# Attention in half-steps: other places for gate spreads, scale loads and the consumers of side products

**Profile.** One profiled execution on the slowest core, in us unless ns is written; L12 is line 12 of the kernel. 1 busy time (PEld: TensorE's weight loads), 2 busy tenths in 40 slices (PEclk: granted clock), 3 DMA queues, 4 the chain that ended last, 5 costly groups with the idle time before them and its releaser, 6 DMA issues.

```text
span 1710.7 us, 22201 instructions
## 1 busy us (share of the span) xinstructions
PE 1233.7 (72%) x6242; PEld 667.8 (39%) x6242; DVE 930.3 (54%) x2500; ACT 736.6 (43%) x1911; POOL 493.0 (29%) x469
## 2 busy tenths in 40 slices
PE   4203999988845776775878877754768998888980
PEld 3102777653324333231423324214214554454550
DVE  5643777547444776866767686607554243444224
ACT  4443666521400455554545555632213344353343
POOL 1374444303032414233241423102771121112120
PEclk7556999855856798988878898667568999999995
DMA  9311222211012313223141322100111000100004
GB/s 340 109 54 49 59 57 61 83 48 49 1 41 65 82 36 98 41 89 94 33 108 33 101 40 91 33 15 2 47 51 29 22 28 25 29 26 27 21 23 150
DMA packets 74068, 102.07 MB, mean 60 GB/s; under 512 B 15353, under 2 KB 52770, under 8 KB 73506
## 3 DMA queue, kind: packets, MB, share of 16 engines
q1 hardware_dynamic: 63602, 80.08, 17.0%
q0 software_dynamic: 9344, 20.07, 3.5%
q10 hardware_dynamic: 1008, 0.51, 0.1%
HBM read 71.25 MB, written 30.29 MB: 59 GB/s over the span
## 4 chain that ended last, share of the span: by engine, by line
PE 59%; DVE 12%; POOL 9%; issue 8%; DMA 6%; ACT 4%; SPq 3%; ACTq 0%; DVEq 0%; POOLq 0%
PE bank L101 53%; PE bank L195 4%; POOL x_scr L1757 4%; POOL x_scr L659 4%; DVE qmax L1133 3%; DMA rc<-den_d 3%; DMA gate_d<-w8T 1%; SPq L1264 1%; SPq L1293 1%; DVE ub L98 1%; DMA yk<-y_scr 1%; ACT ex L1079 1%; PE bank L1657 1%; DVE q_l L92 1%; DVE X L92 1%
## 5 line engine op out<-in xcount | busy, mean ns | idle before, releaser
L1133 DVE TENSOR_REDUCE qmax<-bank 128x1 f32<-128x512 f32 x512 | 329.0, 684 | 122.3 <-PE bank L101 113.7
L1079 ACT ACTIVATE ex<-bank 128x512 f32<-128x512 f32 x512 | 277.8, 594 | 186.7 <-PE bank L101 186.2
L101 PE MATMUL bank<-QS,KS 32*128 32x512 f32 x512 | 143.6, 539 | 130.9 <-DVE qmax L1133 119.9
L98 DVE SCALAR_TENSOR_TENSOR ub<-ST,decay,BXT 128x8 f32<-128x8 f32 x511 | 115.1, 225 | 97.6 <-ACT ST L530 78.8
L101 PE MATMUL bank<-ex,VA 128*32 128x512 f32 x1024 | 163.8, 718 | 0.0
L1762 POOL DMA_INDIRECT y_scr<-yb,di x72 | 69.8, 969 | 317.1 <-ACT yb L1719 312.4
L530 ACT ACTIVATE ST<-ub 128x8 f32<-128x8 f32 x512 | 106.1, 207 | 125.5 <-DVE ub L98 105.8
L101 PEld LDWEIGHTS bank<-QS,KS 32*128 32x128 f32 x512 | 57.2, 198 | 260.3 <-ACT ex L1079 163.1
L101 PE MATMUL bank<-KS,QS 24*128 24x512 f32 x512 | 145.1, 548 | 11.0 <-DVE qmax L1133 11.0
L92 DVE TENSOR_TENSOR vy<-ge,bank 128x512 f32<-128x512 f32 x72 | 49.6, 688 | 140.6 <-PE bank L101 124.5
L664 POOL DMA_INDIRECT y_scr<-yb,di x72 | 69.0, 958 | 112.3 <-ACT yb L561 109.9
(11 more groups left out here) (299 smaller groups left out, 2242.9 us busy)
## 6 DMA issues: line engine op xcount, KB each, us to landing
ST<-gate_d SPq DMA_DIRECT2D x32, 512.0 KB, 5.6
x_scr<-in_fill SPq DMA_DIRECT2D x2, 4680.0 KB, 18.6
xb<-x_scr SPq DMA_DIRECT2D x144, 65.0 KB
yk<-y_scr SPq DMA_DIRECT2D x16, 512.0 KB, 4.1
QS<-qhl SPq DMA_DIRECT2D x96, 64.0 KB
w<-in_l_w SPq DMA_DIRECT2D x16, 256.0 KB, 2.9
scb<-in_l_s SPq DMA_DIRECT2D x16, 256.0 KB, 3.4
y_scr<-yb,di POOLq DMA_INDIRECT x144
```

What stands on the lines that cost most here:

```text
L98: return V.scalar_tensor_tensor(out=o, in0=x, scalar=s, in1=y, op0=op0, op1=op1)
L101: return PE.matmul(o, l, r, start=start, stop=stop)
L1079: A.activation(ex[:, n % 8, :], se_bank[n % 3][:], ACT.Exp, scale=SM_SCALE).then_inc(ex_sem, 1)
L1133: V.tensor_reduce(qmax[:, b % 2, r, 4 * g + q:4 * g + q + 1], sc_bank[j % 3][:], AX_X, ALU.max).then_inc(mx_sem, 1)
```

**Starting point.**

| | before |
|---|---|
| time, median of 3 | 1718.06 us (1717.98 to 1722.39) |
| profiled execution | 1712.04 us, span 1710.7 us |
| mean granted PE clock | 0.811 |
| busy PE, DVE, ACT, POOL | 1233.7, 930.3, 736.6, 493.0 us |
| row maxima, DVE L1133, x512 | 329.0 us busy, 684 ns of one |
| exponentials, ACT L1079, x512 | 277.8 us busy, 594 ns of one |
| gating, POOL L1238, x32 | 74.4 us busy, 2349 ns of one |
| gate spreads, ST<-gate_d, x32 | 512 KB each, 5.6 us to landing |

**Reference program.**

```python
def _L2_attn_ref(x, Wq, Wk, Wv, Wo):      # 16 query heads of 8, 4 key/value heads
    q, k, v = x @ Wq, x @ Wk, x @ Wv
    ...
    q = _rope(q, ...)
    k = _rope(k, ...)
    ...
    scores = jnp.einsum('bhqd,bhkd->bhqk', q, k) / jnp.sqrt(jnp.float32(D))
    p = jax.nn.softmax(scores, axis=-1)
    o = jnp.einsum('bhqk,bhkd->bhqd', p, v)
    ...
    return o @ Wo

def _L2_ffn_ref(x, gate_w, gate_b, expert_w, expert_b):   # top 2 of 8 experts
    ...
    gate_score = jax.nn.softmax(logits, axis=-1)
    expert_out = jnp.einsum('bsd,edo->bseo', x, expert_w) + expert_b
    out = jnp.einsum('bseo,bse->bso', expert_out, gate_score)

# x = x + attn(xn) * silu(ffn(xn)), with xn the layernorm of x
```

**Change tried.**

`q`, `qs`, `k`, `ks` and `f0` to `f3` are consumed one half-step after PE makes them (`LATE`); PE makes q, qs and k one half-step earlier than before, ks in the same one, so that DVE takes the first three where it did and the fourth one later. Router logits, the router's steps, the turned gates and the experts' sums move to later places of the batch, and the tanh and its product with them. The four gate spreads, issued together at place 4 before, are issued one by one at places 19, 21, 23 and 26, and GpSimd's gating follows at 23, 26, 29 and 0. The scale and weight loads, every tenth half-step before, are issued three to a batch at 20, 24 and 28. The denominators' own operations stay where they were (out at 2, read back at 5, reciprocal at 9, reciprocals out at 10 and back at 13). No operation is added or taken away.

```diff
--- before.py
+++ after.py
@@ -953,8 +953,9 @@
     TILES = HALF * 2
     NH, NTILE = HALF * NB, TILES * NB
     H0, H1 = -LEAD - 26, NH + LEAD + 20
-    OFF = {"xnT": -22, "q": -20, "qs": -18, "k": -16, "ks": -14, "v": -6, "m0": 9, "m1": 17, "m2": 25, "m3": 33,
-           "wo": LEAD + 50, "lg": -21, "gT": -13, "f0": -4, "f1": -1, "f2": 4, "f3": 7}
+    OFF = {"xnT": -22, "q": -21, "qs": -19, "k": -17, "ks": -14, "lg": -12, "v": -6, "gT": -1, "m0": 9, "m1": 17,
+           "f0": 21, "f1": 23, "m2": 25, "f2": 27, "f3": 29, "m3": 33, "wo": LEAD + 50}
+    LATE = ("q", "qs", "k", "ks", "f0", "f1", "f2", "f3")
     place = {nb: i for i, (h, nb) in enumerate(sorted(
         (HALF * b + off, (n, b)) for n, off in OFF.items() for b in range(NB)))}
 
@@ -1066,7 +1067,7 @@
 
     def attention_act():
         def misc_at(h, item):
-            b = batch_at(h, OFF[item])
+            b = batch_at(h, OFF[item] + (item in LATE))
             if b is not None:
                 A.wait_ge(made, place[item, b] + 1)
             return b
@@ -1099,7 +1100,7 @@
                     if i >= 2:
                         A.wait_ge(qm_load, 16 * (i - 1))
                     A.activation(nm[:, i % 2, :], misc[0:16, 0:P], ACT.Identity, scale=-1.0).then_inc(taken, 1)
-            if (b := batch_at(h, -18)) is not None:
+            if (b := batch_at(h, -9)) is not None:
                 A.wait_ge(*r2.at("shift", b))
                 A.activation(wl["ee"][:], wl["ee"][:], ACT.Exp).then_inc(exp2, 1)
             if (b := misc_at(h, "gT")) is not None:
@@ -1112,7 +1113,7 @@
                     if q == 0:
                         A.wait_ge(a_sem, b)
                     A.copy(gt[:, q, :], misc[:, 0:D]).then_inc(taken, 1)
-            if (b := batch_at(h, 9)) is not None:
+            if (b := batch_at(h, 31)) is not None:
                 A.wait_ge(*misc_taken("f3", b))
                 if b >= 2:
                     A.wait_ge(x2_done, b - 1)
@@ -1155,7 +1156,7 @@
             if (b := misc_at(h, "lg")) is not None:
                 route("lg", wl, misc, None, M["l2_gb"][:].rearrange("p (q e) -> p q e", q=NQ)).then_inc(taken, 1)
             for i, name in enumerate(steps2[1:]):
-                if (b := batch_at(h, -20 + i // 2)) is not None:
+                if (b := batch_at(h, -11 + i // 2)) is not None:
                     if i == 0:
                         V.wait_ge(*misc_taken("lg", b))
                     else:
@@ -1165,7 +1166,7 @@
                     if name == "w" and b:
                         V.wait_ge(made, place["gT", b - 1] + 1)
                     route(name, wl, None, wl["w8"][:]).then_inc(*r2.one(name))
-            if (b := batch_at(h, 12)) is not None:
+            if (b := batch_at(h, 33)) is not None:
                 V.wait_ge(th_sem, b + 1)
                 stt(th[b % 2][:], th[b % 2][:], 1.0, gt[:], ALU.add, ALU.mult).then_inc(a_sem, 1)
             if (b := misc_at(h, "wo")) is not None:
@@ -1183,14 +1184,16 @@
     sc_load = [sem(f"scale_load{k}") for k in range(2)]
     sc_done = sem("scale_done")
 
-    def scales_at(h):
-        k, rest = divmod(h - 4, 10)
-        return range(k, k + 1) if rest == 0 and 0 <= k < len(SCALES) else range(0)
+    def scales_at(h, offs):
+        for i, off in enumerate(offs):
+            if (b := batch_at(h, off)) is not None:
+                return range(3 * b + i, 3 * b + i + 1)
+        return range(0)
 
     def attention_pool():
         G.memset(QS[0][:].bitcast(F32), 0.0).then_inc(qs_zero, 1)
         for h in range(H0, H1):
-            for k in scales_at(h):
+            for k in scales_at(h, (10, 13, 19)):
                 wt, n, e = SCALES[k]
                 G.wait_ge(sc_load[k % 2], 32 * (k // 2 + 1))
                 G.tensor_tensor(wt[:, e, :], wt[:, e, :], scb[:, k % 2, :], ALU.mult).then_inc(sc_done, 1)
@@ -1217,7 +1220,7 @@
                 G.wait_ge(*pool3.at("qhi", b))
                 G.tensor_tensor(qhl[:, 1, :], wl["q2"][:], qhl[:, 0, :].bitcast(F32), ALU.subtract
                                 ).then_inc(*pool3.one("qlo"))
-            if (b := batch_at(h, -13)) is not None:
+            if (b := batch_at(h, -12)) is not None:
                 G.wait_ge(*misc_taken("ks", b))
                 G.tensor_tensor(wl["k2"][:], wl["k1"][:], wl["k2"][:], ALU.add).then_inc(*pool3.one("k3"))
                 G.wait_ge(*pool3.at("k3", b))
@@ -1232,7 +1235,7 @@
                 if b == 0:
                     G.memset(QS[1][:].bitcast(F32), 0.0).then_inc(qs_zero, 1)
             for q in range(NQ):
-                if (b := batch_at(h, -6 + 2 * q)) is not None:
+                if (b := batch_at(h, (8, 11, 14, 17)[q])) is not None:
                     G.wait_ge(gx_load[q], 16 * (b + 1))
                     own = gx[q].rearrange("p (e t) -> p e t", e=NE)
                     G.tensor_tensor(own, own, XNT[:, b, q * P:(q + 1) * P].unsqueeze(1).to_broadcast([P, NE, P]), ALU.mult
@@ -1246,7 +1249,7 @@
 
     def attention_sp():
         for h in range(H0, H1):
-            for k in scales_at(h + 5):
+            for k in scales_at(h, (5, 9, 13)):
                 wt, n, e = SCALES[k]
                 if k >= 2:
                     S.wait_ge(sc_done, k - 1)
@@ -1269,15 +1272,15 @@
                     S.wait_ge(*misc_taken(f"m{r}", b))
                     S.dma_start(QS[b % 2][24:P:32, r, :].bitcast(F32), nm[:, (4 * b + r) % 2, :].bitcast(F32)
                                 ).then_inc(qm_load, 16)
-            if (b := batch_at(h, -12)) is not None:
+            if (b := batch_at(h, 0)) is not None:
                 S.wait_ge(*misc_taken("gT", b))
                 if b >= 2:
                     S.wait_ge(gx_load[NQ - 1], 16 * (b - 1))
                 S.dma_start(gate_d[b % 2].rearrange("q e t -> e q t"), w8T[:].rearrange("e (q t) -> e q t", q=NQ)
                             ).then_inc(gate_out, 16)
-            if (b := batch_at(h, -11)) is not None:
-                S.wait_ge(gate_out, 16 * (b + 1))
-                for q in range(NQ):
+            for q in range(NQ):
+                if (b := batch_at(h, (4, 6, 8, 11)[q])) is not None:
+                    S.wait_ge(gate_out, 16 * (b + 1))
                     if b:
                         S.wait_ge(made, place[f"f{q}", b - 1] + 1)
                     S.dma_start(gx[q], gate_d[b % 2, q:q + 1].rearrange("o e t -> o (e t)").to_broadcast([P, NE * P])
```

**Effect.** The edit saved 2.4% of the run time.

| | before | after |
|---|---|---|
| time, median | 1718.02 us (1716.48 to 1722.39, 4 runs) | 1677.63 us (1665.49 to 1682.32, 4 runs) |
| ratio | | 0.9764, 95% interval 0.9736 to 0.9792 |
| profiled execution, span | 1710.7 us | 1681.0 us (the longest of its four runs) |
| mean granted PE clock | 0.811 | 0.796 |
| PE busy / not busy in the span | 1233.7 / 477.0 us | 1242.1 / 438.9 us |

The kernel is 40 us faster, 2.4%; 60 us were forecast, and the time lies in the stated range. "Not busy" is the span less PE's busy time, both of the page. The two profiled executions lie 29.7 us apart and not 40, since that of before, at 1712.04 us, was faster than the four timed runs and that of after is the slowest of its four.

What follows compares the result with a forecast made beforehand. The prediction took attention to be bound by a tight ring of PE, DVE and ACT that stops once a batch for the denominators' read; 42 + 9 + 12 + 5 - 8 = 60 us off 1718 gave 1658 us, range 1638 to 1690.

Steps and rivals of the forecast that it cites:

- The stop for the denominators: Attention, once a batch: moving spreads and weight loads away from the small denominators' read saves 6 x 7 = 42 us.
- PE's clock: Attention: after each stop PE runs a few microseconds at half clock; removing that saves 1.5 us each, 9 us.
- Later consumers: Attention: DVE takes q and k products one half-step later, behind its next maxima, so waits less; 12 us over the stage.
- The router away from the projections: Attention: the router's small operations leave the half-steps of the projections, saving 5 us.
- What was given back: Attention: gating before q's split delays q spread and denominators; a product after experts' sums waits for a copy; 8 us lost.
- the strongest way to the other side: Batch start: PE waits for q's spread, 8 us or more in seven batches, ending near 1730 us; slower given 0.03.
- The terms to the good: The four gains forecast in attention: denominators' stop 42, half clock 9, q and k products 12, router 5 us.

**Why the prediction was right in direction and range, and what was mis-sized.**

**Main cause.** The gain comes from the new places (of the spreads, the weight loads, the router and the experts' sums), not from the later consumers (DVE and ACT taking side products a half-step later). They took away three stops of PE in each batch. Before, four gate spreads of 512 KB and a weight load stood ahead of the small read of the denominators, which took 6.8 us to land; DVE waited 6.1 us a batch for it on average, and PE, waiting for DVE, stood 3.6 to 9.2 us. Two more stops of PE, of 2.6 and of 2.1 to 2.4 us, stood behind the two products of q, where DVE also had the router's operations to do. With the new places the read lands in 2.2 us and all three stops are gone, and the kernel fell from 1718.0 to 1677.6 us. With the new places but the consumers where they were it took 1686.4 us, 30 of the 40 us; with the later consumers alone, 1722.3 us, slower than before. The stop for the denominators taken away alone, in two ways, brought 18 and 19 us. What the two smaller stops are worth in time was not run apart.

**The stop for the denominators, forecast at 42 us (six times 7).** This is the term that was most over-sized. That the stop was there, and why, was right. Its size was not: DVE's six waits made 36.8 us, and with only the reciprocal moved four half-steps on, PE waited 34.9 us less for DVE's maxima, but its whole idle time fell by only 24.1 us, since other waits grew, and the kernel took 1701.2 us, 18 less. In the execution that was profiled PE also needed 11.5 us more for the same matmuls, at a mean clock of 0.804 in place of 0.811; the other runs do not show a lower clock. With the spreads moved two half-steps instead, the kernel took 1697.3 us, PE's idle time fell by 17.3 us and its busy time rose by 1.2, and PE waited for GpSimd's gating of the spreads. An idle stretch taken out is worth its length only if no other wait grows in its place.

**PE's clock, forecast to give 9 us.** It gave nothing. The mean clock was 0.796 to 0.807 in the four runs of the changed kernel and 0.811 in the profiled one of before (0.805 to 0.817 in nine others), and PE's busy time rose from 1233.7 to 1242.1 us for the same 6242 matmuls, in the changed kernel's slowest execution. The prediction took the lower clock as a thing that comes behind a stop. It does stand there, for at least 8 us behind the new stop at 742 us; but PE had fallen to it 9 us ahead of that stop, while it was working (busy 7.4 of 9.0 us, its longest wait 0.9 us). With that stop taken out as well, a stretch of 17 us at 0.50 was still there in the same batch, with no stop of 1 us near it, and PE's busy time was 1224.4 us. What lowers the clock stays open here.

The Trainium skill ("TensorE: Matmul & The Clock Gate", "What's actually happening") calls the lower clock the default state, which activity lifts. The trace agrees in part: 0.50 is granted during and behind the stop, but ahead of it as well; and it does not say why two batches with the same work ran at 0.85 and 0.77.

**Later consumers, forecast at 12 us.** They brought 9 us on top of the new places (1686.4 to 1677.6 us), and nothing without them: alone they cost 6 us (1722.3, ratio 1.003), as the turned maxima and gates then waited 28.9 us for DVE to take k from the one bank that they share. The change avoids that, since it makes q, its copy and k a half-step earlier and puts the gates elsewhere; the same two waits did not grow to that there (3.9 us of them for k).

**The router away from the projections, forecast at 5 us.** It looks under-sized, but stays unpriced. PE's two stops behind the products of q made 4.7 to 5.0 us in each batch, and two router operations of DVE, held up beside GpSimd's split of q, fell from 14.5 to 2.6 us in all. But the router's new place was not run by itself. The later consumers alone freed the same two operations (191 and 181 ns in place of 1153 and 907) and took the two stops down to 1.2 us or less, and the kernel was no faster; waits for k, 2.1 and 2.0 us a batch, had come in.

**What was given back, forecast at 8 us.** This is where the shortfall lies, and it was looked for in the wrong place. It is the most under-sized term of the sum. The prediction feared that GpSimd's gating, just before the split of q, would delay q's spread, and as the strongest way to the other side that PE would wait for that spread at the start of each batch. Neither came: GpSimd stood idle 11 us before q's sum, and no such wait is listed for PE in attention. What it delayed was DVE. The gating and scaling now run as one unbroken stretch beside DVE's layernorm, and 24 normalising operations took 1794 ns in place of 341, 41.7 us in place of 6.6; PE waited 29.9 us for them. With one wait added, so that GpSimd begins only behind the normalising, they took 338 ns and the kernel 1631.1 us: the collision cost 46.5 us of an 87 us gain. That it is GpSimd's operations and not the spreads landing in SBUF is shown by a first try, with the normalising five half-steps earlier, which got 12.3 us of the 41.7 out and 10 us of the time: there two normalising operations that had no GpSimd operation beside them took 0.34 and 0.33 us while the DMA engines moved 385 GB/s.

**How much of the number was luck.** The terms to the good were forecast at 68 us and, with the collision out of the way, measured together at 87; what was to be given back was forecast at 8 us and measured at 46.5. That 1677.6 us lies in the range of 1638 to 1690 is in part luck: a stop was priced at more than twice its worth, other gains were left out, and a cost of 46.5 us was not seen, and these errors stood against each other. Of the 87 us, the stop (18 to 19) and the later consumers (9) are priced; the rest was not run apart.

A rule on the ports would have told where to look. The Trainium skill ("SBUF — State Buffer", "Who interferes with whom") has GpSimd and DVE share one pair of SBUF ports as an exclusive lock, held for a whole instruction, and names DVE's tensor_scalar in its two-port mode and tensor_tensor with two SBUF inputs among those that meet it, tensor_reduce not. The traces agree in their times on all three: tensor_scalar 341 without and 1794 ns beside GpSimd, tensor_tensor on 128x32 191 and 1153 ns, the maxima, a tensor_reduce, 684 ns throughout. A port or a mode itself they do not show. The trace of before already held the sign (1153 ns for 32 elements a partition), and the prediction, for a change that takes those operations away from GpSimd, did not ask what would come beside GpSimd in their stead.

**What to carry to other kernels.**

When small operations of one engine are far above their size's time in a profile, look at what runs beside them on the other engine of the pair, and when work of GpSimd is moved, list DVE's SBUF operations at the new place before counting the gain. A place in program order does not fix when a data-driven engine runs: what must not overlap needs a wait, and here one wait was worth more than the whole change. A large transfer ahead of a small read that an engine in the ring waits for is worth moving, but price it by moving it alone, and read PE's idle and busy time apart: of 34.9 us of waits taken out at one place 24.1 us were left in PE's idle time and 18 in the time of the kernel.

**What the runs showed of the hardware that was not expected.**

- Four DVE operations of 0.3 us each, beside an unbroken stretch of GpSimd, took 1.1 to 2.4 us each, and each ended 0.08 us behind one of GpSimd's. GpSimd lost nothing (2355 ns in place of 2349). A busy DMA (385 GB/s) beside them did not slow them: 0.34 us.
- Less idle time on PE did not mean a higher clock: with the stop for the denominators taken out alone, the mean clock of four runs was 0.804 to 0.820, beside 0.807 to 0.816 of the kernel before. PE fell to its lower clock in the midst of work, too, 9 us ahead of a stop, in a stretch with no wait of 1 us.
- In one execution of the kernel after, batches with the same 376 matmuls and the same new stop took 69.0 and 75.1 us, at a clock of 0.85 and 0.77; the kernel's four runs spread over 17 us (1665.5 to 1682.3), those of before over 6 on that occasion, and nine over 11 on another.
